# A three-layer transformer kernel: one projection a group earlier, one mask on GpSimd, one value product a round later

## What was changed

The fills of the middle layer's first projection move from groups 4 to 7 to groups 3 to 6, with the square roots, reductions and the rotation that belong to them one group earlier; the query and key transposes of a half stand at places 2 and 3 of one group instead of 0 and 1 of the next but one. In the causal layers the mask of step 3 goes to GpSimd, whose mask function learns the layout of narrow tiles; the values of a batch's second half are projected at the first turn of round 3 instead of the second turn of round 2; the square root of a half is taken one step later.

```diff
@@ -99,7 +99,7 @@
 
 
 
-POOL_MASKS = (0, 11)
+POOL_MASKS = (0, 3, 11)
 
 
 @dataclass
@@ -175,8 +175,8 @@
     return plan
 
 
-IN_MASKED_ROUNDS = (("X", 0), ("Q0", 0), ("Q1", 0), ("V", 0), ("X", 1), ("Q0", 1), ("Q1", 1), ("QT", 0), ("KT", 0), ("V", 1),
-                    ("QT", 1), ("KT", 1))
+IN_MASKED_ROUNDS = (("X", 0), ("Q0", 0), ("Q1", 0), ("V", 0), ("X", 1), ("Q0", 1), ("Q1", 1), ("QT", 0), ("KT", 0), None,
+                    ("QT", 1), ("KT", 1), ("V", 1))
 
 
 def fills_of(cycle):
@@ -186,8 +186,7 @@
     if cycle + 1 < CYCLES and cycle + 1 != B:
         k = cycle + 1
         if LAYERS[cycle // B][1]:
-            kinds = [(kind, k, a) for kind, a in IN_MASKED_ROUNDS]
-            fills = {divmod(n, 4): what for n, what in enumerate(kinds)}
+            fills = {divmod(n, 4): (what[0], k, what[1]) for n, what in enumerate(IN_MASKED_ROUNDS) if what}
         else:
             fills = {(0, 1): ("X", k, 0), (0, 2): ("Q0", k, 0), (0, 3): ("Q1", k, 0), (1, 0): ("V", k, 0), (1, 1): ("X", k, 1),
                      (1, 2): ("Q0", k, 1), (1, 3): ("Q1", k, 1), (2, 0): ("V", k, 1), (2, 1): ("QT", k, 0), (2, 2): ("KT", k, 0),
@@ -201,8 +200,8 @@
 
 ALONE = [(kind, a) for a in range(2) for kind in ("X", "Q0", "Q1", "V")] + [(kind, a) for a in range(2) for kind in ("QT", "KT")]
 
-BESIDE = {(4, 0): "X0", (4, 1): "Q00", (4, 2): "Q10", (4, 3): "V0", (5, 0): "X1", (5, 1): "Q01", (5, 2): "Q11", (5, 3): "V1",
-          (6, 0): "QT0", (6, 1): "KT0", (7, 0): "QT1", (7, 1): "KT1"}
+BESIDE = {(3, 0): "X0", (3, 1): "Q00", (3, 2): "Q10", (3, 3): "V0", (4, 0): "X1", (4, 1): "Q01", (4, 2): "Q11", (4, 3): "V1",
+          (5, 2): "QT0", (5, 3): "KT0", (6, 2): "QT1", (6, 3): "KT1"}
 
 
 def fill_order():
@@ -632,8 +631,8 @@
                     if k == B - 1 and (g, place) in BESIDE:
                         fill((BESIDE[g, place][:-1], B, int(BESIDE[g, place][-1])))
                     if large and k == B - 1 and (g, place) == max(BESIDE):
-                        maxima(B, (s["hid_act"], g * N_ACT + taken[12][1]), (s["hid_dve"], (g + 1) * N_DVE),
-                               (s["oe_used"], g * E), (t_free, fill_index["KT", B, 1] + 1))
+                        maxima(B, (s["hid_act"], (g + 1) * N_ACT), (s["hid_dve"], (g + 1) * N_DVE), (s["oe_used"], g * E + 2),
+                               (t_free, fill_index["KT", B, 1] + 1))
 
                 x_transpose(0, 0)
                 router(0, 0)
@@ -795,8 +794,8 @@
                         hidden(g, u)
                     if not last:
                         load(LOG_EXP)
-                        if k == B - 1 and g in (5, 6):
-                            root(*half_root(B, g - 5))
+                        if k == B - 1 and g in (4, 5):
+                            root(*half_root(B, g - 4))
                         root(("x", k, g + 1), fn["msx"][:, :], G)
                     for u in range(10, 13):
                         hidden(g, u)
@@ -806,8 +805,8 @@
                         hidden(g, u)
                     if not last:
                         router(g + 1)
-                    if k == B - 1 and g in (3, 5):
-                        root(*rows_root(B + (3, 5).index(g), "ve"))
+                    if k == B - 1 and g in (2, 5):
+                        root(*rows_root(B + (2, 5).index(g), "ve"))
 
             load(LOG_EXP)
             root(*rows_root(0, "ve"))
@@ -1170,7 +1169,7 @@
                             take_sums(r - 1, 1)
                         if n == takes_0:
                             take_sums(r, 0)
-                        if projects and hg in (1, 2) and n == (4 if causal else 9):
+                        if projects and hg in (1, 2) and n == (5 if causal else 9):
                             root_half(cycle + 1, hg - 1)
                         if causal and turn == 0:
                             mask(r, 2)
@@ -1309,20 +1308,20 @@
                         turned(g + 1)
                     xhalf(g)
                     beside(g, 0)
-                    if first_layer and g in (5, 6):
-                        reduce_half(B, g - 5)
+                    if first_layer and g in (4, 5):
+                        reduce_half(B, g - 4)
                     if not last:
                         dve.wait_ge(f["ao_ready"], g + 1)
                         residual(k, g + 1, PS[:, 7, :], None)
                     gated(g, 0)
                     gated(g, 1)
-                    if first_layer and g in (5, 6):
-                        root_half(B, g - 5)
+                    if first_layer and g in (4, 5):
+                        root_half(B, g - 4)
                     if not last:
                         normed(k, g + 1)
                     beside(g, 1)
-                    if first_layer and g in (3, 5):
-                        rows_1(B + (3, 5).index(g))
+                    if first_layer and g in (2, 5):
+                        rows_1(B + (2, 5).index(g))
                     dve.wait_ge(f["w_ready"], g + 1)
                     add_expert(g, par, 0)
                     if not last:
@@ -1332,13 +1331,13 @@
                     if not last:
                         weights(g + 1, 1 - par)
                     beside(g, 3)
-                    if first_layer and g in (3, 5):
-                        rows_2(B + (3, 5).index(g))
-                    if first_layer and g in (3, 4):
-                        normalise(B, g - 3)
+                    if first_layer and g in (2, 5):
+                        rows_2(B + (2, 5).index(g))
+                    if first_layer and g in (2, 3):
+                        normalise(B, g - 2)
                     add_expert(g, par, 2)
-                    if first_layer and g in (5, 6):
-                        rope_half(B, g - 5)
+                    if first_layer and g in (4, 5):
+                        rope_half(B, g - 4)
                     add_expert(g, par, 3)
                 if first_layer:
                     statistics(NG - 1)
@@ -1499,14 +1498,18 @@
 
             def mask(r, n):
                 pool.wait_ge(s["exp_done"], plan.last_unit[r, n] + 1)
+                w = GW - STEPS[True][n][2]
                 (a, _), (b, _) = plan.where[r, n, 0], plan.where[r, n, 2]
-                if b == a + 2:
+                if w <= GW // 2:
+                    blocks = [probs[:, a:a + 2, 0:2 * w].rearrange("p a (b q) -> p a b q", q=w)[:, :, :, 0:P]]
+                elif b == a + 2:
                     blocks = [probs[:, a:a + 4, 0:P]]
                 else:
                     blocks = [probs[:, k:k + 2, 0:P] for k in (a, b)]
                 for block in blocks:
                     ins = nc.gpsimd.affine_select(out=block, in_=block, compare_op=ALU.is_ge, fill=0.0, base=0,
-                                                  pattern=[[0, block.shape[1]], [1, P]], channel_multiplier=-1)
+                                                  pattern=[*([0, some] for some in block.shape[1:-1]), [1, P]],
+                                                  channel_multiplier=-1)
                 ins.then_inc(s["masked_by_pool"], 1)
 
             def attend(first, end):
@@ -1519,6 +1522,9 @@
                         mask(r, 0)
                         if projects and hg == 3:
                             low(k, 1, 1)
+                        if projects and hg == 2:
+                            low(k, 0, 0)
+                        mask(r, 3)
                         if projects and hg == 0:
                             copy_rows(k)
                             squares(k, 0)
@@ -1526,7 +1532,6 @@
                             scale(k, 0)
                             squares(k, 1)
                         if projects and hg == 2:
-                            low(k, 0, 0)
                             low(k, 0, 1)
                             scale(k, 1)
                             low(k, 1, 0)
```

## The program it belongs to

```python
x = x + 0.5 * _L0_ffn_ref(_layernorm(x), ...)    # "f0", causal attention, experts
x = x + _L0_attn_ref(_layernorm(x), ...)         # "at", no mask, rotary embedding
x = x + 0.5 * _L0_ffn_ref(_layernorm(x), ...)    # "f1", as f0

# _L0_ffn_ref, 16 heads of 8:
h = _rms(x, n1_w)
q, k, v = _rms(heads(wq), qn_w), _rms(heads(wk), kn_w), heads(wv)
attn = softmax(where(causal, q @ k.T * HD ** -0.5, -inf))
x = x + (attn @ v) @ wo.T                        # first 32 channels zeroed
xf = _rms(x, n2_w)
wts = top 2 of softmax(xf @ gate_w.T), normalised
moe = wts[0]*o0 + wts[1]*o1 + wts[2]*o2 + wts[3]*o3   # four small gated or gelu networks
return x + moe                                   # first 32 channels of moe zeroed
```

## Baseline

| what | before |
|---|---|
| time, median of 3 | 1574.46 us |
| profiled execution | 1565.99 us, span 1564.3 us |
| matmul engine busy | 1445.1 us (92%) |
| ScalarE busy | 1266.8 us (81%) |
| VectorE busy | 795.3 us (51%) |
| GpSimd busy | 317.8 us (20%) |
| matmul engine, granted clock | 0.98 of full speed |

### One profiled run, no edit

One profiled execution on the slowest core, in us unless ns is written; L12 is line 12 of the kernel. 1 busy time (PEld: TensorE's weight loads), 2 busy tenths in 40 slices (PEclk: granted clock), 3 DMA queues, 4 the chain that ended last, 5 costly groups with the idle time before them and its releaser, 6 DMA issues.

```text
span 1564.3 us, 27368 instructions
## 1 busy us (share of the span) xinstructions
PE 1445.1 (92%) x10368; PEld 544.1 (35%) x10368; DVE 795.3 (51%) x2104; ACT 1266.8 (81%) x1590; POOL 317.8 (20%) x455
## 2 busy tenths in 40 slices
PE   3599999989999979999999999999899999899999
PEld 2122222225666632212222222222222322365656
DVE  6676766345566732332342352246776753455553
ACT  0599999976555549999999999999999999655564
POOL 5442433100002310320320231113243320000000
PEclk8799999999999999999999999999999999999999
DMA  4533324200000130231131131121424231000000
GB/s 142 148 92 94 108 71 128 74 2 1 1 1 1 41 90 25 60 95 25 45 107 28 45 88 47 45 87 49 138 60 135 69 111 48 1 8 14 8 14 14
DMA packets 67583, 92.11 MB, mean 59 GB/s; under 512 B 6128, under 2 KB 43248, under 8 KB 67312
## 3 DMA queue, kind: packets, MB, share of 16 engines
q1 hardware_dynamic: 67440, 90.25, 19.9%
HBM read 48.55 MB, written 41.68 MB: 58 GB/s over the span
## 4 chain that ended last, share of the span: by engine, by line
PE 48%; ACT 24%; issue 17%; DVE 6%; DMA 2%; POOL 2%; SPq 0%; ACTq 0%; POOLq 0%; DVEq 0%
ACT probs L755 23%; PE PS L614 15%; PE PS L544 12%; PE PS L559 7%; PE PS L626 6%; PE PS L462 3%; PE PS L467 1%; PE PS L598 1%; DVE oT L1047 1%; PE PS L585 1%; PE PS L457 1%; DMA EK<-k_rows 1%; PE PS L476 1%; DMA q_rows<-QS 1%; PE PS L480 1%
## 5 line engine op out<-in xcount | busy, mean ns | idle before, releaser
L755 ACT ACTIVATE probs<-PS 128x1024 f32<-128x1024 f32 (+2 forms) x1152 | 1020.6, 1065 | 42.7 <-PE PS L559 38.3
L544 PE MATMUL PS<-probs,V 128*9 128x512 f32 (+3 forms) x5120 | 588.5, 532 | 21.1 <-DVE oT L1047 16.8
L559 PE MATMUL PS<-EQ,EK 64*128 64x512 bf16 (+3 forms) x2560 | 391.9, 354 | 55.0 <-DMA EK<-k_rows 22.4
L559 PEld LDWEIGHTS PS<-EQ,EK 64*128 64x128 bf16 x2560 | 100.4, 93 | 552.5 <-ACT probs L755 486.7
L787 ACT ACTIVATE probs<-PS 128x512 f32<-128x512 f32 x208 | 122.1, 597 | 143.5 <-PE PS L614 142.9
L1047 DVE STREAM_TRANSPOSE oT<-PS 128x512 f32<-128x512 f32 x96 | 68.7, 716 | 249.8 <-PE PS L544 249.3
L614 PE MATMUL PS<-probs,w_ffn 128*128 128x512 f32 x320 | 145.7, 594 | 0.0
L544 PEld LDWEIGHTS PS<-probs,V 128*9 128x9 f32 x5120 | 77.4, 88 | 191.4 <-issue 143.5
L614 PE MATMUL PS<-QS,w_ffn 128*128 128x512 f32 x288 | 139.8, 614 | 0.0
L1441 POOL TENSOR_TENSOR turn_a<-nq 128x256 f32<-128x256 f32 x96 | 60.4, 659 | 368.3 <-DVE nq L976 367.6
L626 PE MATMUL PS<-w_ffn,probs 128*128 128x96 f32 x1024 | 119.9, 275 | 0.0
(11 more groups left out here) (126 smaller groups left out, 1006.8 us busy)
## 6 DMA issues: line engine op xcount, KB each, us to landing
EQ<-q_rows SPq DMA_DIRECT2D x96, 224.0 KB
EK<-k_rows SPq DMA_DIRECT2D x96, 224.0 KB
q_rows<-QS SPq DMA_DIRECT2D x24, 384.0 KB, 2.9
k_rows<-QS SPq DMA_DIRECT2D x24, 384.0 KB, 2.9
q_rows<-QS SPq DMA_DIRECT2D x24, 256.0 KB, 2.3
k_rows<-QS SPq DMA_DIRECT2D x24, 256.0 KB, 2.3
q_rows<-QS SPq DMA_DIRECT2D x24, 128.0 KB, 1.7
k_rows<-QS SPq DMA_DIRECT2D x24, 128.0 KB, 1.7
```

The source lines that it names most:

```text
L544: ins = nc.tensor.matmul(O_sums[BLOCK * h:BLOCK * h + D + 1, off:GW], V[:, k % 2, i, HH * (r % HGS) + h, :], probs[:, slot, col:col + GW - ...
L559: ins = nc.tensor.matmul(PS[:, unit.bank + j, col:col + w], EK[rows_of, r % 2, pair, i * P:(i + 1) * P], EQ[rows_of, r % 2, pair, c * GW + ...
L755: nc.scalar.activation(probs[:, unit.slot:unit.slot + unit.banks, 0:unit.width], PS[:, unit.bank:unit.bank + unit.banks, 0:unit.width], AC ...
```

## Expected

Matmul engine bounds the first expert stage, ScalarE's exponentials the causal attention. 5.7 + 2.5 - 1 gives about 7 us (0.45%) less: 1567.5 us, 8 times in 10 between 1563 and 1572.5.

## On the chip

Run time went down by 1.0%.

The changed kernel takes 1556.48 us (median of 4, 1555.17 to 1557.6) against 1572.74 us (median of 4, 1569.49 to 1575.3): a ratio of 0.9898, interval 0.9883 to 0.9914, or 16 us less. The forecast was 1567.5 us, with 1563 as its lower bound. Two later sets of 20 and 17 executions of the kernel before give 1570.99 and 1571.74 us, so about 15 us is the steadier figure. The profiled executions are 1565.99 us before and 1557.6 us after: they differ by only 8.4 us, and the experiments also ask where the other half of the gain lies.

What follows compares the result with a forecast made beforehand.

Steps and rivals of the forecast that it cites:

- both waits of the transposes for the scaled queries vanish: First expert stage: query transposes stand right behind GpSimd's work, costing 5.7 us in two waits; both were to go.
- about 2.5 us at the stage's end: End of first expert stage: key transfers finish in time, only the barrier stays, so about 2.5 us go.
- about 1 us given back by key transposes that wait for the drain of the query transposes: Expert groups: key transposes follow query transposes in one bank, drained by two VectorE passes of 0.69 us; about 1 us lost.
- the harm that masks ahead of the scaling on GpSimd and a later square root were feared to do: Causal batches: late query transposes, 2 us in each of six projections plus group 3 stalls, give 1580 us; slower: chance 0.05.
- the step that charged these waits by their length alone: First expert stage: what goes is waiting; the two query-transpose waits were counted at 5.7 us.
- The term for the projection, sized 7: First expert stage and its end: 5.7 + 2.5 - 1, about 7 us saved.
- I count nothing for it: Causal attention: moving the third mask to GpSimd gains nothing, as PE waited only 2.0 us for these masks on VectorE.
- cost or give a few tenths: Causal attention: the later square root and later values change the time by only a few tenths.

## Afterwards

### Why the prediction was wrong

The kernel became faster as forecast, but by 16 us (1572.74 to 1556.48; about 15 against larger sets) where 7 were forecast. Two parts make it, measured each by itself: the middle layer's first projection one group earlier, 9.8 us (1561.23 against 1570.99), and the third mask on GpSimd, 4.4 us (1566.63 against 1570.99). Both together without the rest of the change took 1558.11 us against 1571.74. The first is the main cause: it takes two waits of the matmul engine (PE), 5.7 us, and about 3 us of its gap behind the experts off the path, and with the longer of the waits goes a stretch at low clock.

The forecast of 1567.5 us was 11 us too high. About 3 of these lie in its start, the median of three executions, 1574.46, where sets of 20 and 17 executions gave 1570.99 and 1571.74; about 3 in the projection, about 4 in the mask; the rest isn't resolved.

Right: that both waits of the transposes for the scaled queries vanish. They waited 5.7 us for the rotation on GpSimd, and there is no such wait after. Right: about 2.5 us at the stage's end; PE's gap before the middle attention went from 4.93 to 2.04 us, and it now waits for the barrier and not for the keys' transfer. Right: about 1 us given back by key transposes that wait for the drain of the query transposes; that wait is 1.0 us. The sum of these, 7 us, is near what the two traces show from the first copy of the experts to the first exponential of the middle attention: 230.2 us before, 223.7 after. Small: the harm that masks ahead of the scaling on GpSimd and a later square root were feared to do, 2 us in each of six projections. PE waits 0.6 us in four waits for scaled queries in the causal rounds after the change, and not at all with the mask alone moved, so it isn't the mask that makes them late.

Failed, first: the step that charged these waits by their length alone. In a second trace of the kernel before, TensorE's granted clock behind the wait of 3.3 us in group 7 was 0.54 over 7 us, which is nearly all of them at 1.2 instead of 2.4 GHz, and eight matmuls took 6.11 us instead of 3.60; the stage took 234.1 us where the first trace has 230.2. The kernels with the mask alone and with the later values alone have the same wait; their eight matmuls took 6.02 and 4.61 us, their stages 232.8 and 232.7. So the stage is 6.5 us longer than after the change where the clock kept up, and 9.0 to 10.4 us where it fell. The term for the projection, sized 7, measured 9.8; its interval is 7 to 12 us, so the times alone hardly tell the two apart, and the traces carry this step. Behind the gap at the stage's end the clock was 0.54 over 11 us in the second trace and 0.70 in the first; after the change it was 0.84, but 0.69 with the projection alone moved, so no steady gain is shown there (11 us from 572, the last number but two is the granted clock; the whole change, then the projection alone):

```profile
572.00:583.00 11.00, 8.67 (x56) 1.43 (x56) 1.55 (x7) 9.66 (x11) 0.00 (x0) 0.84 0.01 1
```

```profile
572.00:583.00 11.00, 9.18 (x48) 1.26 (x48) 1.12 (x4) 9.32 (x10) 0.00 (x0) 0.69 0.01 1
```

Of 37 executions of before, 22 had a mean clock of 0.978 or less and took 1570.6 to 1574.4 us, 6 had 0.983 and took 1565.8 to 1567.9; the changed kernel had 0.982 or 0.983 in all four. The forecast started from the median, 1574.46, and subtracted what it read in an execution of 1565.99 us whose clock had not fallen there; the 8 us between these two numbers stood on the page and were not asked about. Not all of them belong to the projection: of the 8.0 us between the two traces of before, 3.9 lie in the expert stage, 2.7 ahead of it, and 1.9 between it and the last experts, with half clock behind one wait of a causal round.

The Trainium skill, page "TensorE: Matmul & The Clock Gate", Part 1 on the clock gate, says that the throttled state is the default and activity releases it, and that the number of slow matmuls at a kernel's start is "run-variable". The two traces of one kernel show the like in its middle: the same wait of 3.3 us is followed by a granted clock of 1.00 in one and 0.54 in the other, and in the latter the clock is back at 1.00 over the 7 us after that, in which PE is busy throughout.

Failed, second: the step "I count nothing for it", said of the mask. It took PE's own wait for masks on VectorE (2.0 us) as their whole price. That wait is for the wide masks, which stayed, and is still 2.0 us after; no wait of PE named the mask that moved. The price lay in another wait, that for the transposition of the sums: 16.8 us before, 12.8 with the mask alone moved, 12.2 after. In round 2 of the six causal batches that project the next one, VectorE's rows stand one behind the other, the mask, a key drain, the scaling of earlier outputs and a square root ahead of the transposition that frees the sums' bank. ScalarE, which bounds there, stood idle 1.92 us in such a round and 1.25 with the mask moved. Six times 0.67 us make 4.0 of the 4.4. The other stages agree in size: from the first exponential of the middle attention to the first copy of the last experts, which holds three of the six rounds, four traces with this mask on VectorE took 773.3 to 775.3 us and three without it 771.6 to 772.6. (With the later values alone it was 778.4.)

The step that the later values and root "cost or give a few tenths" is right only in the whole change, and it gave no reason. Moved alone, with mask and root as before, the values cost 12.6 us (1583.58 against 1570.99). Their matmuls had filled PE's wait for VectorE, which grew from 1.72 to 2.81 us; behind it the granted clock was 0.50 to 0.53 in four of six batches, fell a little later in the fifth and held in the sixth. At their new place, the start of round 3, ScalarE waits 0.64 us for the scores behind them in each of the six. With the mask gone and the square root behind the transposition the wait in round 2 is 1.16 us, and the clock is 1.00 behind it. ScalarE then stands idle only 0.26 us there in the first causal cycle, but 0.55 us four exponentials later and the 0.64 us in round 3 take it back: 1.45 us together, against 1.43 with the values and the root left as before. So nothing is gained by these two parts in ScalarE's waits; the times, 1558.11 us without them and 1556.48 with them, have overlapping intervals, and the later root alone wasn't run.

Open is how the 9.8 us of the projection divide in the median between waits and clock. With the transposes one place later in the kernel before, the waits and the low clock inside the group went, but the gap at the end grew to 8.32 us with a granted clock of 0.60 over the 17 us around and behind it, and the kernel took 1567.76 us against 1571.74. Open too is what sets the clock back after the same wait in one execution and not in another.

### What to carry to other kernels

Compare the profiled execution's time with the median before subtracting anything read in it: when they differ by as much as the change is worth, the trace may lack something that most executions have, and the mean clock of each execution is the first place to look; a second trace says where. Price an instruction by what stands behind it on its engine, not only by the wait that names it. Matmuls that fill somebody else's delay are free where they stand: moving them alone leaves the matmul engine idle, with its clock at risk, and they cost what they cost at the new place.

### What the runs showed of the hardware

A wait of TensorE of 3.3 us was followed by full clock in one trace and by a stretch of half clock in three. Waits of 2.81 us in round 2, with the values moved alone, were followed by a clock of 0.50, 0.51, 0.53 and 0.50 over 3 us in four causal batches, by a fall 1.5 us later in a fifth and by full clock in a sixth; before, with 1.72 us, the clock stayed up in the first trace throughout, and fell once in the second:

```profile
1261.00:1264.00 3.00, 2.98 (x20) 0.47 (x22) 2.72 (x5) 0.54 (x1) 2.21 (x3) 0.52 0.47 167
```

There ScalarE's wait for the scores was 2.96 us instead of 1.92. A mask of 128x512 float32 takes 0.64 us on GpSimd and 0.69 us on VectorE (0.75 on average in the narrow layout), and with the narrow layout of step 3, four blocks of 128 in one instruction, added, GpSimd's mean is 0.645 us.
